# Score maxima in single PSUM banks, a third score slot, constant rows sent whole, the bounds' sum on GpSimd

## The diff under test

Maxima are computed in items of one PSUM bank (512 columns) in a ring of three, instead of two banks in a ring of two; in the second tile a head takes two items, whose maxima a small reduction joins. The bank that this frees is a third slot for the scores. An item waits for the padding of its own head. The constant rows are sent whole, all eight groups in the opening. The side chain's places move up to three or four steps on. The second attention's bound is a sum of two clamped products, added on GpSimd, instead of a maximum of two products on VectorE. At the second attention's start the values' matmuls go ahead of the wait for the normed heads, six idle matmuls follow them, and VectorE takes the projection into x after the fifth product.

```diff
@@ opening, SyncE
-                sp.dma_start(rk[M_ROW:, n, :, 0:EARLY], a["rk_rows"][:, :, 0:EARLY]).then_inc(loaded_rows, 16)
+                sp.dma_start(rk[M_ROW:, n], a["rk_rows"]).then_inc(loaded_rows, 16)
             sp.dma_start(rq[M_ROW:], a["rq_rows"]).then_inc(loaded_rows, 16)
             sp.dma_start(x_all[:], a["x_own"]).then_inc(small_loaded, 16)
+            for n in range(FIRST_ROWS_LOADED, GROUPS):
+                sp.dma_start(rk[M_ROW:, n], a["rk_rows"]).then_inc(later_rows, 16)
@@ first attention, SyncE (the halves' transfers between the spreads are gone)
-            for n in range(FIRST_ROWS_LOADED, GROUPS):
-                sp.dma_start(rk[M_ROW:, n, :, 0:EARLY], a["rk_rows"][:, :, 0:EARLY]).then_inc(later_rows, 16)
...
-            for n in range(GROUPS):
-                sp.dma_start(rk[M_ROW:, n, :, EARLY:], a["rk_rows"][:, :, EARLY:]).then_inc(last_rows, 16)
+            for chunk in range(1, len(CHUNKS)):
+                for part in range(3):
+                    spread_part(sp, rk_all, rows_k, TERM_K, part, chunk, keys_spread[chunk])
+                for part in range(3):
+                    spread_part(sp, rq, rows_q, TERM_Q, part, chunk, queries_spread[chunk])
@@ first attention
-        SMALL_BANK, ST_BANK, ST_SLOTS, O_BANK, ITEM_BANK = 0, 1, 2, 3, 4
+        SMALL_BANK, ST_BANK, ST_SLOTS, O_BANK, ITEM_BANK, ITEM_SLOTS = 0, 1, 3, 4, 5, 3
-        UNITS = (((0, 1), (2, 3)), ((0,), (1,), (2,), (3,)))
+        UNITS = (tuple((hh, 0) for hh in range(4)), tuple((hh, part) for hh in range(4) for part in range(2)))
@@ TensorE, maximum_scores
-                    if g < GROUPS:
-                        pe.wait_ge(vector_padded.sem, vector_padded.at(g, 2) + 1)
-                    else:
-                        pe.wait_ge(pool_padded.sem, pool_padded.at(g - GROUPS, 2))
-                    pe.wait_ge(scalar_padded.sem, scalar_padded.at(g, 2) - 1)
-                if i >= 2:
-                    pe.wait_ge(item_taken.sem, i - 1)
+                if part == 0:
+                    wait_padded(pe, g, hh)
+                if i >= ITEM_SLOTS:
+                    pe.wait_ge(item_taken.sem, i - ITEM_SLOTS + 1)
+                if t == 1 and part == 0:
+                    nc.tensor.matmul(dst, queries, rk[:, n, hh, 0:512], start=True, stop=True).then_inc(item_psum.sem, 1)
+                    return
@@ VectorE, maximum (second tile)
+                nc.vector.tensor_reduce(halves_max[:, g % 2, hh, part:part + 1], item_bank(i), X, ALU.max).then_inc(item_taken.sem, 1)
+                if (hh, part) == (3, 1):
...
+                    nc.vector.tensor_reduce(negm[:, g % 2], halves_max[:, g % 2], X, ALU.max, negate=True).then_inc(joined.sem, 1)
@@ side chain (places on TensorE; ScalarE and VectorE likewise)
-                if now(52):
+                if now(55):
                     second.pe_keys_by_head(pe, 0, 1, bank)
-                if now(57):
+                if now(60):
                     pe.wait_ge(second.scan_done.sem, second.scan_done.at(0, 4))
                     second.linear(bank, 0, 0, 0).then_inc(second.q_psum.sem, 1)
@@ Second.vector_maxima
-        nc.vector.tensor_tensor(self.m[:, half], q, at(highest), ALU.mult).then_inc(self.m_step.sem, 1)
-        nc.vector.tensor_tensor(self.low[:], q, at(lowest), ALU.mult).then_inc(self.m_step.sem, 1)
-        dve.wait_ge(self.m_step.sem, self.m_step.at(it, 3 * half + 2))
-        nc.vector.tensor_tensor(self.m[:, half], self.low[:], self.m[:, half], ALU.max).then_inc(self.m_step.sem, 1)
+        if (it, half) != (0, 0):
+            dve.wait_ge(self.m_ready.sem, self.m_ready.at(it, half))
+        nc.vector.scalar_tensor_tensor(self.m[:, half], q, 0.0, at(highest), ALU.max, ALU.mult).then_inc(self.m_step.sem, 1)
+        nc.vector.scalar_tensor_tensor(self.low[:], q, 0.0, at(lowest), ALU.min, ALU.mult).then_inc(self.m_step.sem, 1)
+
+    def pool_maxima(self, pool, it, half):
+        pool.wait_ge(self.m_step.sem, self.m_step.at(it, 2 * half + 2))
+        self.nc.gpsimd.tensor_tensor(self.m[:, half], self.low[:], self.m[:, half], ALU.add).then_inc(self.m_ready.sem, 1)
+        pool.wait_ge(self.m_ready.sem, self.m_ready.at(it, half + 1))
@@ second attention, VectorE
+                    if (it, c) == (0, 0):
+                        small.vector_y(dve, 1, side_bank)
+                        small.vector_stats(dve, F1_1, 1)
...
             multiply(0, 0, 3, True)
-            small.vector_y(dve, 1, side_bank)
-            small.vector_stats(dve, F1_1, 1)
@@ second attention, TensorE
             vals(0, 1)
+            vals(0, 0)
+            stay_awake(nc, k, ps[:, ACC_BANK], 6)
             pe.wait_ge(small.heads_read.sem, small.heads_read.at(1, 2))
             small.pe_nT(pe, 1, side_bank)
-            vals(0, 0)
             small.pe_y(pe, 1, side_bank)
```

More of the change, by code:

```diff
@@ L48 @@
 FIRST_ROWS_LOADED = 4
-EARLY = T // 2
 H = 16
@@ L133, in stay_awake, with spread_part @@
                          start=True, stop=True)
-def spread_part(sp, operand, rows, terms, part, chunk, spread, cols=slice(None)):
+def spread_part(sp, operand, rows, terms, part, chunk, spread):
     g0, g1 = CHUNKS[chunk]
@@ L141, in spread_part, with phase_a1 @@
         if taken == part:
[L142 to L153, removed]
+            sp.dma_start(operand[t * GROUP_ROWS:(t + 1) * GROUP_ROWS, g0:g1, :],
+                         rows[g0 * GROUP_ROWS:g1 * GROUP_ROWS, part, :]).then_inc(spread, 16)
+def phase_a1(nc, a, x_all, k, rows_q, rows_k, rq, rk_all, rk, v1, small_loaded, loaded_rows, later_rows, queries_spread, keys_spread):
     S = NB // FT
@@ L579, in __init__ @@
         self.turned_back = sem("turned_back", 2)
-        self.m_step = sem("m_step", 6)
+        self.m_step = sem("m_step", 4)
+        self.m_ready = sem("m_ready", 2)
         self.q_psum = sem("q_psum", 2)
@@ L641, in phase_first @@
         negm = sb("negm", [P, 2, 4])
+        halves_max = sb("halves_max", [P, 2, 4, 2])
         mrows = sb("mrows", [P, P], BF16)
@@ L660, in phase_first @@
         large_loaded = sem("large_loaded")
-        later_rows = ctx.enter_context(nc.semaphore("a2_later_rows"))
-        last_rows = ctx.enter_context(nc.semaphore("a2_last_rows"))
         bias_step = sem("bias_step", 5)
@@ L669, in phase_first @@
         item_taken = sem("item_taken")
+        joined = sem("joined")
         split_step = sem("split_step", 5)
@@ L686, in items_at @@
             if g == -1:
-                return [("max", 0, 0), ("max", 0, 1), ("max", 1, 0), ("rows", 0, 0), ("max", 1, 1)]
+                return [("max", 0, u) for u in range(4)] + [("max", 1, 0), ("max", 1, 1), ("rows", 0, 0), ("max", 1, 2), ("max", 1, 3)]
             if g + 1 < RUNS and at == (4 if blocks_of(g) == NB else 3):
@@ L690, in items_at @@
             if g + 2 < RUNS:
[L691 to L694, removed]
+                each = len(UNITS[tile_of(g + 2)]) // blocks_of(g)
+                here += [("max", g + 2, u) for u in range(at * each, (at + 1) * each)]
             return here
@@ L701, in phase_first, with item_bank, wait_padded @@
         last_unit = lambda g: number[("max", g, len(UNITS[tile_of(g)]) - 1)]
-        def item_banks(i):
-            return ps[:, ITEM_BANK + 2 * (i % 2):ITEM_BANK + 2 * (i % 2) + 2, :].rearrange("p a b -> p (a b)")
+        def item_bank(i):
+            return ps[:, ITEM_BANK + i % ITEM_SLOTS]
+        def wait_padded(pe, g, hh):
+            if g < GROUPS and hh < (3 if g == 0 else 2):
+                pe.wait_ge(vector_padded.sem, hh + 1 if g == 0 else 2 * g + hh + 2)
+            elif hh >= 2:
+                pe.wait_ge(scalar_padded.sem, 2 * g + hh - 2)
+            else:
+                pe.wait_ge(pool_padded.sem, pool_padded.at(g - GROUPS, hh + 1))
         def wait_rows_turned(engine, g):
@@ L719, in split @@
             def split(g):
-                pool.wait_ge(item_taken.sem, last_unit(g) + 1)
+                if g < GROUPS:
+                    pool.wait_ge(item_taken.sem, last_unit(g) + 1)
+                else:
+                    pool.wait_ge(joined.sem, g - GROUPS + 1)
                 if g >= 1:
@@ L732, in pad @@
             def pad(p, hh):
-                pool.wait_ge(keys_spread[spread_of(p)], SPREAD)
+                pool.wait_ge(keys_spread[chunk_of(group_of(p))], SPREAD)
                 into, of, scale = padded(p, hh)
@@ L766, in _ @@
         def _(sp):
[L767 to L774, removed]
-            for n in range(FIRST_ROWS_LOADED, GROUPS):
-                sp.dma_start(rk[M_ROW:, n, :, 0:EARLY], a["rk_rows"][:, :, 0:EARLY]).then_inc(later_rows, 16)
-            for part in range(3):
-                spread_part(sp, rk_all, rows_k, TERM_K, part, 2, keys_spread[3], slice(EARLY, T))
-            for n in range(GROUPS):
-                sp.dma_start(rk[M_ROW:, n, :, EARLY:], a["rk_rows"][:, :, EARLY:]).then_inc(last_rows, 16)
+            for chunk in range(1, len(CHUNKS)):
[3 more added lines that the diff above has]
```

(118 more changed lines are left out.)

4 lines of the change are left out of this document (1 added, 3 removed).

## The computation

```python
att = einsum('bhtd,bhsd->bhts', q * hd**-0.5, k) / sqrt(hd)     # 32 score maps, hd = 4
att = softmax(where(causal, att, -inf), -1).reshape(B, H, 2, T, T)
att = att[:, :, 0] - lambda_full * att[:, :, 1]
x = x + rms_normed(einsum('bhts,bhsd->bhtd', att, v)) @ w_proj
x = x + ffn(layernorm(x))
scores = einsum('bshq,bshk->bshqk', Q, K)                        # per token: 16 heads, 64 x 64, masked
x = x + einsum('bshqk,bshk->bshq', softmax(scores), V) @ Wo + bo
x = x + ffn(layernorm(x))
```

## Baseline

| | before |
|---|---|
| median of 3 runs | 357.52 us (356.68 to 358.44) |
| the profiled execution's own time | 351.68 us |
| its span on the slowest core | 349.6 us (cores 344.2 to 349.6) |
| TensorE, VectorE busy | 77%, 77% |
| ScalarE, GpSimd busy | 47%, 58% |
| first attention, second attention | about 25 to 153 us, 153 to 340 us |

### One profiled run, no edit

The page is one execution under the profiler, slowest core; times in us unless marked ns, Lnnn a source line. Parts: engine busy times, 40 slices in busy tenths (PEclk is TensorE's granted clock), DMA queues, the critical chain, the costliest instruction groups (busy, mean ns, idle before and its releaser), DMA issues.

```text
span 349.6 us, 7227 instructions; the slowest of 8 cores (344.2 to 349.6 us)
## 1 busy us (share of the span) xinstructions
PE 270.9 (77%) x2987; PEld 208.9 (60%) x2987; DVE 269.1 (77%) x325; ACT 165.6 (47%) x295; POOL 204.2 (58%) x159
## 2 busy tenths in 40 slices
PE   0757678467877889866788899998697987969992
PEld 0433445234555545444687868876586986959881
DVE  1557837438766665576899999999999999999932
ACT  1353717425656754534665654446336454243612
POOL 2001302495534440129899996974799999788600
PEclk9985959859999999996989999999999999989996
DMA  7422348400000000000000000000000000000000
GB/s 201 69 71 60 83 133 202 168 5 2 2 2 3 2 2 2 3 2 0 0 3 0 2 0 2 0 2 0 2 2 0 2 2 0 2 0 0 9 1 8
DMA packets 6896, 9.15 MB, mean 26 GB/s; under 512 B 1552, under 2 KB 5552, under 8 KB 6736
## 3 DMA queue, kind: packets, MB, share of 16 engines
q1 hardware_dynamic: 6288, 7.91, 8.5%
q10 hardware_dynamic: 576, 0.79, 1.0%
HBM read 6.57 MB, written 0.13 MB: 19 GB/s over the span
## 4 chain that ended last, share of the span: by engine, by line
DVE 31%; PE 11%; issue 11%; ACT 2%; DVEq 0%; POOL 0%
DVE b_ev_ring L1270 15%; DVE b_p_ring L1224 12%; PE ps L1413 8%; PE ps L586 1%; DVE b_kmax L609 1%; DVE b_kmin L610 1%; PE ps L1430 1%; ACT b_kmaxr L615 1%; ACT b_kminr L615 1%; PE ps L587 0%; DVE b_m L629 0%; PE ps L547 0%; DVE s_bn L447 0%; DVE b_low L630 0%; DVE s_g L526 0%
## 5 line engine op out<-in xcount | busy, mean ns | idle before, releaser
L1314 POOL TENSOR_TENSOR b_p_ring<-b_p_ring,b_m 128x2048 f32<-128x2048 f32 (+7 forms) x48 | 156.5, 3297 | 31.7 <-DVE b_p_ring L1224 31.5
L1024 DVE TENSOR_REDUCE a_negm<-ps 128x1 f32<-128x1024 f32 (+1 forms) x48 | 58.4, 1223 | 39.0 <-PE ps L826 38.8
L1413 PE MATMUL ps<-k_first,b_ev_ring 128*128 128x128 f32 (+3 forms) x576 | 73.7, 279 | 16.1 <-DVE b_ev_ring L1270 15.9
L1366 ACT ACTIVATE b_p_ring<-b_p_ring 128x2048 f32<-128x2048 f32 (+7 forms) x48 | 66.1, 1408 | 41.0 <-POOL b_p_ring L1314 41.0
L1224 DVE TENSOR_TENSOR b_p_ring<-ps,b_key 128x2048 f32<-128x2048 f32 (+7 forms) x48 | 79.4, 1658 | 1.9 <-PEq L638 1.9
L1270 DVE TENSOR_TENSOR b_ev_ring<-b_p_ring,ps 128x2048 f32<-128x2048 f32 (+7 forms) x48 | 78.9, 1654 | 0.0
L1413 PEld LDWEIGHTS ps<-k_first,b_ev_ring 128*128 128x128 f32 (+3 forms) x576 | 63.5, 138 | 21.7 <-DVE b_ev_ring L1270 20.1
L1413 PE MATMUL ps<-k_first,b_p_ring 128*128 128x128 f32 (+3 forms) x576 | 74.1, 280 | 2.5 <-ACT b_p_ring L1366 2.5
L1413 PEld LDWEIGHTS ps<-k_first,b_p_ring 128*128 128x128 f32 (+3 forms) x576 | 65.6, 140 | 5.3 <-ACT b_p_ring L1366 3.7
L1009 ACT ACTIVATE a_ex<-ps 128x512 f32<-128x512 f32 (+1 forms) x96 | 45.1, 488 | 44.5 <-PE ps L865 35.9
L726 POOL CAST a_mrows<-a_negm 128x4 bf16<-128x4 f32 x48 | 9.1, 189 | 64.5 <-DVE a_negm L1024 62.4
(11 more groups left out here) (162 smaller groups left out, 225.0 us busy)
## 6 DMA issues: line engine op xcount, KB each, us to landing
rk<-in_rk_rows SPq DMA_DIRECT2D x16, 128.0 KB, 3.9
k_wqkv<-in_wqkv SPq DMA_DIRECT2D x1, 2048.0 KB, 11.4
rk_all<-rows_k SPq DMA_DIRECT2D x24, 64.0 KB, 2.4
a_x_keys<-in_x_keys SPq DMA_DIRECT2D x2, 256.0 KB, 5.5
k_wo<-in_wo SPq DMA_DIRECT2D x1, 512.0 KB, 11.5
k_small<-in_small ACTq DMA_DIRECT2D x1, 419.5 KB, 6.9
k_halves<-in_halves SPq DMA_DIRECT2D x1, 352.0 KB, 9.5
k_first<-in_first ACTq DMA_DIRECT2D x1, 256.0 KB, 3.8
```

The lines of the kernel that those rows point to most:

```text
L1024: nc.vector.tensor_reduce(negm[:, g % 2, heads[0]:heads[-1] + 1], src, X, ALU.max, negate=True).then_inc(item_taken.sem, 1)
L1314: nc.gpsimd.tensor_tensor(pc, pc, over_rows(m[:, half].rearrange("p i h -> p (i h)"), c), ALU.subtract).then_inc(shifted.sem, 1)
L1366: nc.scalar.activation(pc, pc, ACT.Exp).then_inc(exp_done.sem, 1)
L1413: last = nc.tensor.matmul(ps[0:width, bank, b // IB * P:(b // IB + 1) * P], rows[:, r, b:hi].rearrange("p i h -> p (i h)"), k["ident"][:], ...
```

## Timing with the edit

Run time went down by 8.4%.

The changed kernel takes 324.63 us (median of four; 323.66 us for the profiled execution). The kernel before takes 357.1 us, the median of the three runs at 356.68 to 358.44 us and of one more at 351.43 us: a ratio of 0.916, 95% interval 0.899 to 0.933. On another occasion the changed kernel took 324.57 us beside 352.27 us (median of seven), a ratio of 0.921 (0.915 to 0.927), a gain of 27.7 us. In some executions the cores of one die have a lower granted clock and take longer (332.22 us, at 0.88 against 0.95, in one of the four here), and the ratios leave these out. The prediction was 347.5 us with a range down to 339 us: the direction was right, the gain almost three times the 10 us that were forecast.

The account below looks back on a forecast made before the run. TensorE was taken to limit the first attention stage and VectorE the last; 4.1 + 3 + 2 + 3 + 2 + 1.5 - 2, about 13 us, cut to 10, gave 347.5 us, range 339 to 356.5.

Parts of the forecast that it names:

- The side chain: First attention stage: no gain was forecast for its later places; it was said to run nearly to the stage's end.
- the danger: Keys, scans and bounds end after the scores, TensorE stands, early transfers delay 4 us: about 360 us; slower: 0.09.
- four lines of other kinds: First-stage TensorE waits: 9.3 us without releaser, 5.9 us padding, 4.1 us constant rows, 4.2 us exponentials freeing score slots.
- The bound: Border and last stage: VectorE loses the third bound instruction, 0.69 us the first time, about 2 us together.
- Transfers: Opening and first attention: early whole rows remove 4.1 us and perhaps half of 9.3 us, but delay first scores 2 us.
- The wait with no named releaser: First attention stage: TensorE's 9.3 us wait, perhaps half removed by early constant rows; 3 us in the sum.
- a granted clock of 0.73: TensorE's clock from 25 to 60 us in the first attention stage; stated without a gain in the sum.
- The wait for the projection: Last stage: VectorE loses its 3.00 us wait behind the values' matmuls; GpSimd may keep half, so 1.5 us.
- The third slot: First attention stage: a third score slot gives back most of TensorE's 4.2 us wait for exponentials, say 3 us.
- One head's padding: First attention stage: waiting for one head's padding instead of four gives about 2 us of 5.9 us.
- Single-bank items: First attention stage: eight half-width reductions with a join cost VectorE more, where it has room; no size given.
- The discount from 13 to 10 us: Whole kernel: of about 13 us summed gains, 10 us were taken, since several waits can pass into each other.

## Afterwards

### Why the prediction was right in direction and far too small in size

The main cause of the outcome is that four things for which TensorE or VectorE stood were taken away at once, three in the first attention and one in the second. Each was undone alone, against 324.57 us for the changed kernel:

- With the old order of transfers put back, the kernel took 331.28 us: constant rows and weights that land earlier are worth 6.7 us.
- With the side chain (the first tile's projection, feed-forward and later keys, run between the second tile's scores) back at its old places, up to four steps earlier, it took 330.61 us: 6.0 us.
- With the maximum for the second attention's bound back on VectorE, instead of a sum on GpSimd, it took 331.03 us: 6.5 us.
- With two score slots instead of three, it took 326.55 us: 2.0 us.

Old places and two slots together took 331.04 us, so these two are worth 6.5 us together and not 8.0 us. If the others add up, the runs account for 19.7 of the 27.7 us. The rest was not run apart. The traces put about 2.7 us of it in the second tile and about 1 us in the second attention, and the remainder stays open.

- **The side chain, forecast at nothing, and named as the danger.** This is the step that failed outright. The chain's steps stand in TensorE's order, and at five of them it waited for 6.0 us in the second tile (the second 128 queries of the first attention). They were to be read in the view of waits, one or two us each, and the forecast added up only four lines of other kinds. The danger was that the chain, placed later, would end after the scores and stop TensorE. It did not: these waits were gone and the second tile is 10.9 us shorter. With the old places put back alone the 6.0 us of waits returned.
- **The bound, forecast about 2 us, measured 6.5.** The forecast counted the maximum at 0.69 us each time, from one instance at which GpSimd was idle. Of the three others one took 0.69 us too, but two took 1.54 and 4.41 us beside a busy GpSimd, and they ended 0.55 us behind GpSimd's instruction. The product just before each, of the same size but with one operand in PSUM, kept its 0.68 us, so the two operands in SBUF make the difference. The Trainium skill's page "SBUF — State Buffer", section "Who interferes with whom", states that a VectorE instruction with two SBUF inputs contends with a GpSimd instruction that reads SBUF. The traces agree in all three such instances read: 1.54 and 4.41 us before, and 4.38 us with the maximum put back.
- **Transfers, forecast a gain of 4.1 + 3 us less 2 us, measured 6.7.** The direction was right and the net somewhat small. By medians over the cores the earlier transfers took 7.9 us from the first tile (the first 128 queries) and put 1.2 us on the opening. Two terms were mis-sized or missing. The wait with no named releaser, 9.3 us, was to be halved, but the sum had 3 us for it. Its 6.6 us piece was a chain: the weights lay behind the rows in the queue, GpSimd waited for them in order, scaled them (2.77 us) and padded (3.11 us), and TensorE stood for the padding. With the rows out of the queue's middle the weights start 15 us earlier. The forecast also named a granted clock of 0.73 in this stage and gave it no term. The clock was 0.50 (1.2 GHz) from 44 to 54 us and from 68 to 76 us, from within each of the two long stalls on, and is 1.00 (2.4 GHz) from 40 to 76 us after the change. Its mean in the first tile was 0.80 before and is 0.98 after; with the old transfers alone it was 0.78.
- **The wait for the projection, forecast 3 us of which half is kept, so 1.5.** The stretch from the second attention's first product to its first product with the values fell from 13.75 to 10.68 us, so by 3.07 us. With the bound's maximum back on VectorE the rest of the kernel was 184.87 us against 182.84 before, so about 2 us were lost again behind it and about 1 us stays. That is near the forecast. The earlier values' matmuls, the six idle matmuls and the later projection were not run apart.
- **The third slot, forecast 3 us, measured 2.0.** That is near, but it holds only beside the new places: with the old ones the slot gave 0.5 us in the second tile.
- **One head's padding, forecast 2 us.** The 5.9 us were two waits for VectorE's padding, 4.16 us up to 25.07 us and 1.73 us up to 29.44 us. The second is gone. The first is 5.50 us now, up to 27.18 us: VectorE's first padding begins at 26.69 us instead of 23.94 us, when the transfer that spreads its keys has landed. No run put the wait for all heads back, so what it is worth stays open.
- **Single-bank items, forecast only as a cost.** With two slots and the old places the second tile took 63.98 us against 67.31 before, a gain of 3.3 us that the forecast lacked. About 0.6 us of it goes with the bound; the rest goes with these items, their ring of three or the wait for one head, which were not told apart.
- **The discount from 13 to 10 us.** The terms add up to 13.6 us, and the forecast took 10 because waits can pass into each other. One pair shows this: while the chain stopped TensorE at its old places, the third slot brought only 0.5 us of its 2.4 us in the second tile. Since both were changed, nothing was lost by it here.

### What to carry to other kernels

Add up the many short waits of one kind (here a chain's five steps, 6.0 us) before leaving them out, and follow a long wait without a named releaser to the engine that ends just before it. Where an instruction occurs several times, read every instance: the mean of its line hides what stood beside it. In a queue that is taken in order, early transfers also pull forward what lies behind them (here the weights, by 15 us). And count what follows a stall: here two stalls of 4.1 and 6.6 us ran into 10 and 8 us at half the clock, and the two steps around them became 5.5 and 7.2 us shorter with the change.

### What the runs showed of the hardware

A VectorE maximum of 128x512 f32 with both operands in SBUF took 0.69 us beside an idle GpSimd and up to 4.41 us beside a GpSimd subtraction over SBUF; products of the same size with one operand in PSUM took 0.68 us beside the same subtraction. A sum of the same size took 1.28 us on GpSimd, with both operands in SBUF. There it lay between two subtractions, and the last stretch became 4.5 us shorter although GpSimd's busy time in it rose from 145.57 to 151.83 us.

TensorE's granted clock was 1.00 while it was busy from 34 to 42 us, fell to 0.50 while it stood up to 46.24 us, and was 1.00 again from 54 us, after it had worked on at 0.50 for some 8 us.
